# Spread query and key rows eight partitions apart, one copy for both halves, cleared query rows and a second key set

**Profiler page.** How to read it: one execution, slowest core, us unless ns; L and a number is a source line. 1 busy time by engine, 2 the same in 40 slices (tenths; PEclk the granted TensorE clock), 3 DMA queues, 4 the chain that set the end, 5 groups by cost and what they waited for, 6 DMA issues and landing times. The chain is left out here.

```text
span 9434.6 us, 128268 instructions
## 1 busy us (share of the span) xinstructions
PE 7355.3 (78%) x50772; PEld 3341.1 (35%) x50964; DVE 5658.5 (60%) x7314; ACT 4141.2 (44%) x7813; POOL 2018.3 (21%) x2182
## 2 busy tenths in 40 slices
PE   5778777787777877778777787877877777787777
PEld 2333333343333433334333343333333333333333
DVE  4574665746657466573755747557475574755647
ACT  3434444344443444444444444444444543445434
POOL 1131221312113031130311313113131130312203
PEclk8888888888888888888888888888888888888889
DMA  2110011100111001110010100101101011010110
GB/s 58 15 25 10 16 19 15 25 10 16 19 24 17 9 16 21 21 17 9 17 23 20 18 10 15 25 17 18 15 11 25 17 18 15 15 20 17 19 15 18
DMA packets 154615, 172.31 MB, mean 18 GB/s; under 512 B 27992, under 2 KB 151064, under 8 KB 151416
## 3 DMA queue, kind: packets, MB, share of 16 engines
q1 hardware_dynamic: 153976, 163.55, 9.6%
HBM read 47.42 MB, written 4.19 MB: 5 GB/s over the span
## 5 line engine op out<-in xcount | busy, mean ns | idle before, releaser
L1600 ACT ACTIVATE B<-psum 128x512 f32<-128x512 f32 (+3 forms) x4096 | 1878.4, 519 | 1943.1 <-PE psum L562 705.2
L1041 DVE TENSOR_REDUCE neg_maxes<-psum 128x2 f32<-128x1024 f32 (+3 forms) x2048 | 1995.8, 1020 | 925.0 <-PE psum L525 421.4
L461 PE MATMUL psum<-B,wall 128*128 128x512 f32 (+3 forms) x4264 | 1672.1, 540 | 812.9 <-POOL B L2008 314.5
L461 PEld LDWEIGHTS psum<-B,wall 128*128 128x128 f32 (+1 forms) x4264 | 790.6, 233 | 1482.8 <-issue 563.7
L587 PE MATMUL psum<-B,V 128*18 128x512 f32 (+3 forms) x8192 | 1024.8, 575 | 16.9 <-ACT B L1600 16.9
L1968 POOL TENSOR_TENSOR B<-B 128x512 f32<-128x512 f32 x512 | 645.2, 1268 | 1005.6 <-DVE B L1363 1005.6
L1921 POOL CAST peak_parts<-peakT 16x128 bf16<-16x128 f32 x256 | 71.6, 280 | 3488.6 <-DVE peakT L1052 3488.6
L560 PE MATMUL psum<-Q,K 51*128 51x512 bf16 (+3 forms) x2048 | 544.9, 331 | 64.2 <-ACT B L1600 36.9
L461 PE MATMUL psum<-B,Q 128*128 128x512 f32 x1024 | 562.0, 677 | 36.8 <-DVE wT L1409 36.8
L522 PE MATMUL psum<-K,Q 48*128 48x128 bf16 (+3 forms) x2048 | 441.6, 344 | 179.5 <-DVE neg_maxes L1041 91.8
L1031 DVE TENSOR_TENSOR B<-B 128x512 f32<-128x512 f32 x128 | 88.1, 689 | 687.3 <-ACT B L1613 687.3
(11 more groups left out here) (342 smaller groups left out, 12467.0 us busy)
## 6 DMA issues: line engine op xcount, KB each, us to landing
Q<-qp SPq DMA_DIRECT2D x588, 64.0 KB
K<-kp SPq DMA_DIRECT2D x588, 64.0 KB
Q<-in_w SPq DMA_DIRECT2D x16, 2048.0 KB, 7.3
Q<-B SPq DMA_DIRECT2D x192, 64.0 KB
Q<-peak_parts SPq DMA_DIRECT2D x768, 4.0 KB
K<-B SPq DMA_DIRECT2D x96, 64.0 KB
K<-pair SPq DMA_DIRECT2D x96, 64.0 KB
N<-in_x SPq DMA_DIRECT2D x17, 256.0 KB, 3.3
```

What stands on the lines that cost most here:

```text
L461: return te.matmul(dst, lhsT, rhs, start=first, stop=last)
L1041: v.tensor_reduce(neg_maxes[:, :].rearrange("p (g f x) -> p g f x", g=GROUPS, f=2)[:, g, :, k], ring(n)[:, :, 0:w], AX.X, ALU.max, negate= ...
L1600: fn(prob[:, u % 2, j, lo:T], second_bank(m)[:, lo:T], ACT.Exp).then_inc(exped, 1)
```

**Starting point.**

- median of 3 runs: 9452.29 us (9407.58 to 9455.68)
- the profiled execution: 9436.42 us, span 9434.6 us
- PE, DVE, ACT, POOL busy: 78%, 60%, 44%, 21% of the span
- mean granted TensorE clock: 0.857 of full speed
- DMA queue of the kernel's copies: 153976 packets, 163.55 MB, 9.6% of 16 engines

**Reference program.**

```python
def reference(x, ...):                       # x: (16, 512, 128)
    xn = layernorm(x)
    x = x + L0_attn(xn) + L0_ffn(xn)         # "l0": distances of variance-scaled q, k; "f0": causal attention, then experts
    xn = layernorm(x)
    x = x + L1_attn(xn) + L1_ffn(xn)         # "l1": rotary attention with a slope per head:
                                             #   attn = q @ k.T * scale + min(k_pos - q_pos, 0) * slope * 8
    xn = layernorm(x)
    x = x + L2_attn(xn) + L2_ffn(xn)         # scan; "f2": causal rotary attention, then experts
    xn = layernorm(x)
    x = x + L3_attn(xn) + L3_ffn(xn)
    return x
# each attention: softmax(scores) @ v, 16 heads x 8 channels, 512 queries x 512 keys
```

**Change tried.** The row of slot s, channel d and half h moves from partition 64 h + 8 s + d to 64 h + 8 d + s, so that 16 rows, eight partitions apart, hold both halves; the weights' columns are reordered once, before the loop, to make the source rows stand in that order, and one copy of 16 rows takes the place of two of 8. Peaks and extra rows take the rows with remainder 6 and 7. All score products now contract 64 rows; rows that must not count are zero in Q, so POOL clears buffer 1 of Q twice a pass (new), and buffer 0 as before, now with one operation instead of two. For l1, where some products must leave the extra rows out, the keys are also copied into buffer 1 of K. The filler ahead of l1 goes from 24 to 12 matmuls.

```diff
-PEAK_ROW = 48
-EXTRA_ROW = 51
-DATA_ROWS, PEAK_ROWS, EXTRA_ROWS = 48, 51, 57
+ROW_STEP = 8
+data_row = lambda slot: slot
+peak_row = lambda part: ROW_STEP * part + 6
+extra_row = lambda i: ROW_STEP * i + 7
...
-                        for half in range(2):
-                            rows = slice(half, P, 2)
-                            if name == "f0":
-                                src = (f0_q if side == "q" else f0_k)(part, rows)
-                            else:
-                                src = (qp if side == "q" else kp)[rows, part, :]
-                            gat[buf].did(sp.dma_start(dst[HALF * half + D * s:HALF * half + D * s + D, pairs, :], src))
+                        if name == "f0":
+                            src = (f0_q if side == "q" else f0_k)(part)
+                        else:
+                            src = (qp if side == "q" else kp)[:, part, :]
+                        rows = slice(data_row(s), data_row(s) + ROW_STEP * (2 * D - 1) + 1, ROW_STEP)
+                        gat[buf].did(sp.dma_start(dst[rows, pairs, :], src))
+                        if name == "l1" and side == "k":
+                            gat[buf].did(sp.dma_start(dst[rows, G:2 * G, :], src))
...
-                    gat[0].did(sp.dma_start(every(Q, EXTRA_ROW + s, slice(0, G)), vp[:, Q_PARTS[s], 0:T]))
+                    gat[0].did(sp.dma_start(every(Q, extra_row(s), slice(0, G)), vp[:, Q_PARTS[s], 0:T]))
...
                 load(x_in[bass.ds((b + 1) & (NB - 1), 1), :, :])
+                wait_for(sp, "g_f0_rows")
                 for g in range(GROUPS):
                     gather("f0", (0, 1) if g == 0 else (2, 3) if g == 1 else (g + 2,))
...
-                sp.wait_ge(mixed, 2 * UNITS)
+                wait_for(sp, "g_f2_rows")
                 gather("f2", range(NSLOT))
...
-            operand = lambda tile, name, i, half, rows, cols: tile[HALF * half:HALF * half + rows, BUF[name] * G + i, cols]
+            operand = lambda tile, name, i, half, cols, buf=None: tile[HALF * half:HALF * half + HALF, (BUF[name] if buf is None else buf) * G + i, cols]
...
-                        te.matmul(bank(half)[:, w:T], *both(half, DATA_ROWS, slice(w, T)), start=True, stop=False)
+                        te.matmul(bank(half)[:, w:T], *both(half, slice(w, T), 1), start=True, stop=False)
...
-                    te.matmul(bank[:, 0:lo + P], *both(PEAK_ROWS, slice(0, lo + P)), start=True, stop=False)
+                    te.matmul(bank[:, 0:lo + P], *both(slice(0, lo + P), 1), start=True, stop=False)
...
+            for n, (first_of, m) in enumerate(REORDERED):      # ahead of the loop, once
+                for i in range(m):
+                    te.transpose(ps[n][:, i * P:(i + 1) * P], W(first_of, i * P, P), W("ident")).then_inc(pro_pe, 1)
+            te.wait_ge(pro_vec, 5)
+            for n, (first_of, m) in enumerate(REORDERED):
+                for i in range(m):
+                    mm(ps[3 + n][:, i * P:(i + 1) * P], B[:, 10 + n, i * P:(i + 1) * P], W("reorder")).then_inc(pro_pe, 1)
...
-                idle(4, 24)
+                idle(4, 12)
                 wait_for(te, "g_l1_eye", "v_f1_x")
                 attend(["l1"])
...
-            for half in range(2):
-                g.memset(K[HALF * half + 32:HALF * half + HALF, :, :], 1.0).then_inc(pro_pool, 1)
...
-            def clear_rows():
-                for half in range(2):
-                    ins = g.memset(Q[HALF * half + 32:HALF * half + HALF, 0:G, :].bitcast(mybir.dt.uint32), 0)
-                    did(ins, "g_l1_rows" if half else None)
+            def clear_rows(buf, name):
+                did(g.memset(Q[:, buf * G:buf * G + G, :].bitcast(mybir.dt.uint32), 0), name)
...
                 g.sem_inc(batch_taken, 1)
+                clear_rows(1, "g_f0_rows")
                 for g_ in range(GROUPS):
                     split_peak("l0", g_)
...
-                clear_rows()
+                clear_rows(0, "g_l1_rows")
                 split_k("l1", "v_l1_kr")
...
+                g.wait_ge(mixed, 2 * UNITS)
+                clear_rows(1, "g_f2_rows")
                 for g_ in range(GROUPS):
                     split_peak("l1", g_)
...
-                clear_rows_again()
+                clear_rows(0, "g_cleared")
```

More of the change, by code:

```diff
@@ L70, in constants @@
     ident = np.eye(P, dtype=f)
-    group = (p[:, None] % H == p[None, :] % H).astype(f)
+    head, channel = 2 * (p % G) + p // HALF, p % HALF // G
+    group = (head[:, None] == head[None, :]).astype(f)
     inv_freq = (1.0 / np.float32(10000.0) ** (np.arange(0, D, 2, dtype=f) / f(D))).astype(f)
@@ L80, in constants @@
         "ident": ident, "mean128": np.full((P, P), 1 / 128, f), "mean512": np.full((P, P), 1 / 512, f),
-        "head_mean": group / f(8), "head_var": (p[:, None] % H == parity[None, :]).astype(f) / f(7), "head_center": ident - group / f(8),
-        "cos": np.repeat(cos, H, 0), "sin": np.repeat(sin, H, 0),
+        "head_mean": group / f(8), "head_var": (head[:, None] == parity[None, :]).astype(f) / f(7), "head_center": (p[:, None] == channel[None, :] * H + head[None, :]) - (p[:, None] % H == head[None, :]) / f(8),
+        "cos": cos[channel], "sin": sin[channel],
         "keep": (p >= 32).astype(f)[:, None],
@@ L85, in constants @@
         "pick": np.concatenate([np.repeat((np.arange(E2) == e).astype(f)[:, None], P, 1) for e in range(4)], 1),
+        "reorder": (p[:, None] == channel[None, :] * H + head[None, :]).astype(f),
         "eps5": np.full((P, 1), 1e-5, f), "eps6": np.full((P, 1), 1e-6, f), "eps_l0": np.full((P, 1), 1.1920929e-07, f),
@@ L108, in position_rows @@
     out[1] = -out[0]
+    out[2] = 1
     return out
@@ L312, in build @@
         both_halves = (slice(0, T // 2), slice(T // 2, T))
+        REORDERED = (("f0_wq", 2), ("a1_wq", 4), ("f2_wq", 4))
+        REORDERED_ROWS = (("f0_qn", 2), ("f2_bq", 4), ("f2_qn", 2))
         block = ctx.enter_context(nc.Block())
@@ L349, in variances @@
                 for s in range(NSLOT):
-                    gat[0].did(sp.dma_start(every(Q, EXTRA_ROW + s, slice(0, G)), vp[:, Q_PARTS[s], 0:T]))
-                    gat[0].did(sp.dma_start(every(K, EXTRA_ROW + s, slice(0, G)), vp[:, K_PARTS[s], T:2 * T]))
+                    gat[0].did(sp.dma_start(every(Q, extra_row(s), slice(0, G)), vp[:, Q_PARTS[s], 0:T]))
+                    gat[0].did(sp.dma_start(every(K, extra_row(s), slice(0, G)), vp[:, K_PARTS[s], T:2 * T]))
             def load(source):
@@ L359, in distances @@
                 for part in range(3):
[L360 to L363, removed]
+                    gat[0].did(sp.dma_start(every(Q, extra_row(part), slice(0, G)), slope_rows[:, part, :]))
+                    gat[0].did(sp.dma_start(every(K, extra_row(part), slice(0, G)), position(0).unsqueeze(1).to_broadcast([1, H, T])))
+                    gat[0].did(sp.dma_start(every(Q, extra_row(3 + part), slice(0, G)), position(1).unsqueeze(1).to_broadcast([1, H, T])))
+                    gat[0].did(sp.dma_start(every(K, extra_row(3 + part), slice(0, G)), slope_rows[:, part, :]))
             def place_peaks(name, g):
@@ L369, in place_peaks @@
                 for part in range(3):
-                    sp.dma_start(every(Q, PEAK_ROW + part, slice(BUF[name] * G + 2 * g, BUF[name] * G + 2 * g + 2)),
+                    sp.dma_start(every(Q, peak_row(part), slice(BUF[name] * G + 2 * g, BUF[name] * G + 2 * g + 2)),
                                  peak_parts[:, at % 2, part, :]).then_inc(peaks_placed[g], 16)
@@ L380, in _ @@
             load(x_in[0:1, :, :])
+            for part in range(3):
+                gat[0].did(sp.dma_start(every(K, peak_row(part), slice(0, 2 * G)), position(2).unsqueeze(1).to_broadcast([1, 4 * G, T])))
             gather("l0", range(NSLOT), "first")
@@ L515, in first @@
                 bank = lambda half: ring(n)[:, half, :]
-                both = lambda half, rows, cols: (operand(Q, name, i, half, rows, at), operand(K, name, i, half, rows, cols))
+                both = lambda half, cols, buf=None: (operand(Q, name, i, half, at), operand(K, name, i, half, cols, buf))
                 if name == "l0":
                     for half in range(2):
-                        ins = te.matmul(bank(half), *both(half, EXTRA_ROWS, slice(0, T)), start=True, stop=True)
+                        ins = te.matmul(bank(half), *both(half, slice(0, T)), start=True, stop=True)
                 elif name in CAUSAL_ATTN:
                     for half in range(2):
-                        te.matmul(bank(half)[:, 0:w + P], *both(half, DATA_ROWS, slice(0, w + P)), start=True, stop=False)
+                        te.matmul(bank(half)[:, 0:w + P], *both(half, slice(0, w + P)), start=True, stop=False)
                     for s in range(2):
@@ L529, in first @@
                         if w:
-                            te.matmul(bank(half)[:, 0:w], *both(half, EXTRA_ROWS, slice(0, w)), start=True, stop=True)
```

(45 more changed lines are left out.)

**After the run.** The kernel now needs 2.8% less time.

The kernel after takes 9180.02 us (median of 4 runs, 9161.09 to 9202.27) against 9437.17 us for the kernel before (4 runs); the ratio is 0.9722 with a 95% interval of 0.9701 to 0.9743, so 257 us or 2.8% less. The profiled execution took 9179.03 us, its span is 9177.2 us, and the mean granted clock rose from 0.857 to 0.881.

A forecast was written before the change was run, and what follows sets the result against it. The prediction took the copies' landing to bound the time where the change acts. Gains of 88, 40, 15 and 10 us less 10 us sum to 143 us, cut to 125 us: 9327 us, range 9250 to 9420 us.

The forecast's parts named there:

- The loss it named: Across the pass: stages starting earlier meet a lower clock or the next wait, cutting the summed 143 us to 125 us.
- eight neighbouring rows were the price of a copy: Copies ahead of l1: 1.07 us each to land because of neighbouring rows; sixteen rows eight apart should let issue set the pace.
- The prediction's way to a slower kernel: Ahead of l1: if 1 KB pieces limit copies, landing is 13 us later each pass, about 9650 us; chance of slower 0.06.
- The earlier start of l1: Ahead of l1: copies land 8 to 9 us earlier, this pass gains 6.6 us; taken as 5.5 us, 88 us in 16 passes.
- The bound by VectorE's step: Ahead of l1: the layer's last VectorE step, at 4372.92, is among the other start conditions, limiting this pass's gain to 6.6 us.
- The end of a pass: At pass end: SyncE waits 43.0 us in 15 passes for the last key copies; 40 us of it goes.
- The f2 gather: At the gather ahead of f2: a gain of perhaps 10 us.
- The second l0 scores: In l0: the second scores wait 20.2 us in all, of which 15 us goes.
- The reordering ahead of the loop: Before the loop: a one-time cost of about 10 us.
- The terms for copies and filler: Over the whole kernel: the gains less the reordering's cost sum to 143 us, 125 us after part is lost again.

**Why the prediction had the direction right and the size wrong.**

**The main cause, and the step that was missing.** Forecast were 9327 us, 9250 to 9420 us; measured are 9180 us, so the gain is more than twice the 125 us forecast. The larger part of the gain comes from the score products contracting 64 rows instead of 48, 51 or 57. With only the row count put back in the changed kernel, it took 9343.22 us, 0.9896 of the kernel before, instead of 9180.02 us, 0.9722: by that run the rows are worth 1.74% of 9437 us, 164 us, and all that the change does besides is worth about 98 us (66 to 131 us by the interval). The rows act through TensorE's granted clock: from l1's first product to the f2 gather it was 0.89 with 64 rows and 0.82 with fewer, and the stretch took 102.2 against 109.8 us, at the same number of matmuls and the same 216 ns for the shortest of them. Of the two levels, 1.2 and 2.4 GHz, the low one stood for 21.6 us of that stretch with 64 rows and for 39.8 us with fewer. That run's scores leave some rows out, so its data differ; but in a variant with two copies of 8 neighbouring rows per slot, where the row counts of before leave every value as it is, fewer rows cost 88 us, and the clock of that stretch was 0.83 instead of 0.87. So that the rows act is shown with equal values; that they are worth as much as 164 us here rests on the run whose data differ.

The step that failed is a term put at nothing: the prediction has no term for the wider products, and it said that some of the gain would be lost to a lower clock, where the clock rose. The loss it named is there without the wider products: with the row count put back the stretch took 109.8 us at 0.82, against 107.0 us at 0.83 in the kernel before, and the wider products more than made it up.

The Trainium skill, TensorE: Matmul & The Clock Gate, in part 1 on the clock gate, says that activity releases the throttle and that the clock has two levels. These runs agree with the two levels; in them products of equal number, columns and shortest duration were granted different clocks when their contraction rows differed. Why the rows matter to the grant isn't shown here; that they do is what both pairs of runs show.

**That eight neighbouring rows were the price of a copy was right.** In a variant with two copies of 8 rows per slot, the rows eight apart gave 9248.08 us and the same rows as neighbours 9582.44 us. Ahead of l1, 36 copies of 64 KB then held l1 for 25.1 us from the first issue when spread, 0.70 us each and paced by the issue, and for 41.4 us as neighbours, 1.15 us each at 56 GB/s. The prediction's way to a slower kernel, that the number of 1 KB pieces limits a copy, falls with that: the pieces were the same. One copy of 16 rows in place of these two of 8 took the time further, from 9248.08 to 9180.02 us.

The Trainium skill, SBUF — State Buffer, in the section on the DMA port swizzle, says that bandwidth goes with the ports that the partitions reach, 27.2 GB/s each; by its table eight neighbouring rows reach two ports. An estimate from that page is 2 x 27.2 = 54 GB/s, and the 56 GB/s of the run with neighbours are near it; the 61 GB/s of the kernel before at the same place lie 12% above.

**The earlier start of l1 was sized at 5.5 us a pass and measured 4.2 us**, 68 us in all instead of 88. It starts 21.2 us after the first copy on average, 19.5 us in a pass at full clock, and in every pass VectorE's last step of the layer ends 0.1 us before it. The copies, put at 0.8 us of issue each, were issued at 0.66 us each and no longer hold it. The bound by VectorE's step had been named rightly; in other passes the layer's own products ran at a lower clock and ended later. Copies and filler had to change together: the filler halved in the kernel before gained nothing (ratio 1.0007, 0.9993 to 1.002), and 24 filler matmuls in the kernel after brought its ratio from 0.9722 to 0.9777, so the shorter filler is worth about 52 us there.

**The end of a pass was sized at 40 us and gave 21 us.** SyncE's wait of 43.0 us for the last key copies is gone, but the stretch from the output store to the first l0 product only went from 4.01 to 2.64 us a pass. TensorE stood idle 4.9 us ahead of its first product of a pass before and still 3.5 us after (52.0 us in 15 passes), ended by nothing that the profile names. A wait that ends last hides the next one, which here is 1.4 us shorter, not 2.9.

**The f2 gather was sized at 10 us, and copies held f2 for about 5.5 us in all.** The profile of before put 15.9 us of the wait of f2's first product down to key copies; the following rows show what ended it. Timeline at the start of f2, kernel before first, kernel after second:

```profile
4508.06 1.15 ACT L1762 ACTIVATE B<-B,wall 128x1024 f32<-128x1024 f32 x1
...
4509.47 0.29 PE L522 MATMUL psum<-K,Q 48*128 48x128 bf16 x2 [4.92 <-DMA K<-kp]
```

```profile
4374.08 1.15 ACT L1792 ACTIVATE B<-B,wall 128x1024 f32<-128x1024 f32 x1
...
4375.32 0.29 PE L533 MATMUL psum<-K,Q 64*128 64x128 bf16 x2 [4.76 <-issue]
```

ScalarE's step ends 0.26 us before TensorE starts in the one and 0.09 us in the other; the idle time is nearly the same, 4.92 and 4.76 us, under two different names. In the kernel before f2 starts 0.1 us after that step in 10 of 16 passes and 0.26 to 1.48 us after it in the other six, where it starts 0.8 to 0.9 us after the last copied packet: there copies held it. In the kernel after it is 0.1 us in all 16. The rest of the 1.1 us a pass by which this stretch shrank goes with a clock of 0.71 instead of 0.69.

**Two small terms.** The second l0 scores waited 20.2 us for copies in all and wait no more; that stretch became 1.14 us shorter a pass, 18 us, with 15 forecast. The reordering ahead of the loop was put at 10 us; the first pass begins 2.1 us later.

**The sum.** The terms for copies and filler were forecast at 125 us net, and the run without the wider products shows 98 us for them; the 164 us of the wider products had no term at all. Open is the stretch from f0's last first-score product to the l1 gather, where no copy is waited for: it went from 79.3 to 77.2 us, stayed at 77.5 us with the row count put back, and took 82.9 us in the kernel before with 12 filler matmuls; its granted clock in these four was 0.93, 0.97, 0.96 and 0.87, and no part of the change could be named for that.

**What to carry to other kernels.**

Where many small copies fill SBUF, look at how many partitions each one writes and how they are spaced: the same bytes in the same number of copies landed at the pace of the issue with rows eight apart and at 56 GB/s with neighbours. When an edit changes the shape of matmuls, compare the granted clock stage by stage, even if a single product costs the same: here that was worth more than the waits by which the edit was forecast. And before a wait is booked as a gain, look at what ends just before the waiting instruction starts, and how long the next wait behind it is.

**What the runs showed of the hardware that was not expected.**

- Score products with 64 contraction rows were granted a clock of 0.89 in l1's attention, those with 48 or 57 rows 0.82, at equal count and equal shortest duration (216 ns); in a second pair of kernels, with equal values, it was 0.87 and 0.83.
- The issue of a copy takes SyncE the same time whether it is 64 or 128 KB: 0.66 us a copy before and after. Halving the count therefore halves the issue time.
- Twelve filler matmuls more ahead of l1 did not help the clock of l1: 0.88 with 24 and 0.89 with 12 in the kernel after.
